# Attentions of a conv-attention-experts chain put in another order, with one rounding on another engine and the output stored by tiles

## The chip, the cores and the metric

The kernel runs on 8 cores of one Trainium2 chip. Each core computes two of the sixteen images, alone: no core talks to another. The metric is the device time of the slowest core in microseconds.

## The reference, cut to what matters

An image of 96 channels and 16 by 16 positions goes through a row-wise gated recurrence, a group norm with two small reflections, and then, as 256 tokens of 96 channels, twice through attention and experts:

```python
t = t + attn(ln(t))      # 6 heads of 16, causal, softmax(q k^T * scale) v, then a projection
t = t + experts(ln(t))   # 4 experts, hidden 384, the best 2 of 4 by a softmax over 4 gate scores
t = t + attn(ln(t))      # the same shape, other weights
t = t + experts(ln(t))
# first layer: scale 1/sqrt(16) over the 256 tokens; second: scale 1/sqrt(96)
def experts(x):
    probs = softmax(x @ gate_w + gate_b)
    kept = probs * (among the two largest);  kept = kept / (sum(kept) + 1e-9)
    return sum_e kept[e] * (gelu(x @ w1[e] + b1[e]) @ w2[e] + b2[e])
```

The second attention is stated on blocks of tokens in the original layer; here it is applied to the 256 tokens of an image, like the first. All is float32.

## The kernel before, in words

Each core holds B = 2 images, called elements 0 and 1, each of 256 tokens in two tiles of 128 (HALF). The order of the work is written out by hand, one program per engine, and the engines meet at semaphores. An engine works its program strictly in order, so what stands behind a waiting instruction waits too. TensorE (block.tensor) does all products and transposes, ScalarE (block.scalar) the exponentials, gelus and most copies out of PSUM, VectorE (block.vector) norms, maxima, differences and sums, GpSimd only powers. SyncE issues the loads at the start and the stores at the end.

PSUM has eight banks, and each element owns four of them: own_bank(b, k). Which task uses which is set by small tables: TOK and GATE bank 0, V and PV bank 2, QK banks 1 to 3, SCORES pairs (0, 1), (2, 3), (0, 1) for the three pairs of heads, SHIFT and HEADS bank 3, HIDDEN of the experts banks 1 and 2.

A product of full precision is made of three products of rounded halves: high weights with high tokens, low weights with high tokens, high weights with low tokens. round_tokens (line 404, ScalarE) copies the transposed tokens rounded to xh, and split_tokens (line 1144, VectorE) subtracts to get the low part xl. Likewise round_qk (line 409, ScalarE) and split_qk (line 1149, VectorE) make the parts of queries and keys; neg_high keeps two slots for each element, and from the third pair on round_qk waits until the split of the pair two before is done.

One attention of one element goes: transpose_tokens; project_qk for three pairs of heads, the first of which waits for xh and then for xl; scores and reduce_scores (blocks' maxima) for each pair; make_shift and transpose_shift; copy_shift; shifted_scores, the scores once more with the maximum taken off; exp; project_v and copy_v; weighted_values in two halves of three heads; copy_pv, transpose_pv, normalise_heads, transpose_heads, copy_heads, project_heads; add_attention, norm_stats, a power on GpSimd (line 310) and norm_apply; then transpose_tokens for the experts. The work of the two elements is interleaved on TensorE. In layer 0 both attentions run together; in layer 1 element 0's attention begins while element 1 is still in the experts of layer 0, and lines 934 to 941 finish its scores at the boundary. keep_warm (line 512) multiplies a zero tile into a bank that is free, as filler.

The experts (lines 903 to 933) go through 12 blocks of hidden units: expert_hidden, gelu on ScalarE, expert_out, and VectorE adds each expert times its gate. At the end (lines 942 to 946) both tiles of an element are transposed into one bank, ScalarE copies them to out_sb (line 506) and SyncE stores the element (line 272).

Two places by their lines: the third pair of shifted scores of either element waits for that element's first two exponentials (line 733), since SCORES gives it the banks of the first pair; and seven products of keep_warm (line 896) stand ahead of the transposes of element 0's tokens for the experts.

## Time and profile before

| | us |
|---|---|
| runs shown | 153.65, 153.68, 162.05; median 153.68 |
| the profiled execution's own time | 153.77 |
| its span on the slowest core (core 3) | 152.0 |
| spans of the eight cores | 150.6 to 152.0 |
| TensorE busy | 142.6 (94%) |
| VectorE busy | 92.9 (61%) |
| ScalarE busy | 82.3 (54%) |
| GpSimd busy | 19.9 (13%) |

The span is from the first to the last instruction of the slowest core; the execution's own time holds also what lies around it. Busy time is the time in which an engine had an instruction of the program in work; TensorE's products are pipelined, so a busy TensorE is not one at its peak, and filler counts as busy. In the rows below times are from the start of the span in microseconds. Rows of TensorE list products that begin one after another on one line together, with their count.

### The profile page before, as it was taken

The numbers are of one execution on the slowest core, as the hardware profiler recorded it, in microseconds if no ns is written. First come the engines' busy times: TensorE is split into PE (matmuls) and PEld (weight loads), VectorE is DVE, ScalarE is ACT, GpSimd is POOL, SyncE is SP. The second block draws the span as 40 slices with busy tenths as digits, with TensorE's granted clock in tenths as the row PEclk, the third lists the DMA queues.
The fourth block names the chain that finished last, engine by engine and source line by source line (L and its number), as shares of the span: only waits on it lengthen the run. The fifth ranks groups of instructions, "written<-read, shape, count | busy, mean of one in ns | idle before, by whom it ended". The sixth has DMA issues, their size and how long they took to land.

```text
span 152.0 us, 3843 instructions; the slowest of 8 cores (150.6 to 152.0 us)
## 1 busy us (share of the span) xinstructions
PE 142.6 (94%) x1509; PEld 117.9 (78%) x1509; DVE 92.9 (61%) x366; ACT 82.3 (54%) x225; POOL 19.9 (13%) x40
## 2 busy tenths in 40 slices
PE   6999899999789799999999999999999899999991
PEld 5667567778466478876789999988677678999990
DVE  3147887877778769743238857796277413853711
ACT  3033556675477375747545545856662754564541
POOL 7612000000001300001040141000000104014000
PEclk9999999999999999999999999999999999999998
DMA  5999950000000000000000000000000000000001
GB/s 142 204 299 306 335 192 0 6 0 4 0 4 2 0 0 0 4 0 4 0 0 0 4 0 2 0 4 2 0 0 4 0 0 0 4 0 0 4 0 52
DMA packets 1377, 6.01 MB, mean 40 GB/s; under 512 B 176, under 2 KB 400, under 8 KB 1104
## 3 DMA queue, kind: packets, MB, share of 16 engines
q1 hardware_dynamic: 1200, 5.54, 12.2%
q10 hardware_dynamic: 160, 0.23, 0.7%
q8 instruction: 12, 0.20, 0.5%
q14 instruction: 5, 0.04, 0.1%
HBM read 5.57 MB, written 0.20 MB: 38 GB/s over the span
## 4 chain that ended last, share of the span: by engine, by line
PE 73%; DVE 16%; ACT 5%; issue 3%; POOL 0%; DVEq 0%
PE psum L832 13%; PE psum L515 13%; PE psum L813 5%; PE psum L767 4%; PE psum L817 4%; PE psum L814 4%; DVE i_cell L1074 2%; PE psum L742 2%; PE psum L676 2%; PE psum L680 2%; PE psum L758 2%; ACT cell_tanh L366 2%; PE psum L706 2%; PE psum L751 2%; DVE i_kept L1071 2%
## 5 line engine op out<-in xcount | busy, mean ns | idle before, releaser
L515 PE MATMUL psum<-idle 128*128 128x512 f32 (+1 forms) x113 | 36.5, 446 | 1.2 <-DVE idle L954 1.2
L448 ACT ACTIVATE act_h<-psum,ffn_w 128x256 f32<-128x256 f32 x48 | 22.5, 473 | 18.1 <-PE psum L817 18.1
L832 PE MATMUL psum<-ffn_w,act_h 128*128 128x96 f32 x192 | 27.9, 271 | 0.0
L832 PEld LDWEIGHTS psum<-ffn_w,act_h 128*128 128x128 f32 x192 | 25.0, 191 | 0.1
L515 PEld LDWEIGHTS psum<-idle 128*128 128x128 f32 x113 | 20.7, 205 | 5.0 <-DVE idle L954 1.2
L813 PE MATMUL psum<-xh,w_high 128*128 128x256 f32 x48 | 17.3, 361 | 0.2
L817 PE MATMUL psum<-xl,w_high 128*128 128x256 f32 x48 | 13.8, 288 | 0.0
L310 POOL TENSOR_TENSOR ln_rstd<-ln_var,half_neg 128x2 f32<-128x2 f32 x8 | 5.6, 698 | 61.1 <-DVE ln_var L1136 61.0
L814 PE MATMUL psum<-xh,w_low 128*128 128x256 f32 x48 | 13.5, 280 | 0.0
L416 ACT ACTIVATE neg_high<-psum,const 112x256 fp32r<-112x256 f32 x24 | 9.8, 472 | 4.9 <-PE psum L680 4.8
L431 ACT ACTIVATE probs_T<-psum 128x384 f32<-128x384 f32 x24 | 10.1, 492 | 3.9 <-PE psum L758 3.9
L1159 DVE TENSOR_REDUCE blk_max<-psum 128x6 f32<-128x768 f32 x12 | 11.3, 953 | 1.2 <-PE psum L715 1.0
L548 PEld LDWEIGHTS psum<-hid,lstm_w 112*48 112x48 f32 x120 | 5.6, 123 | 8.0 <-DVE hid L1086 6.9
L1240 DVE SCALAR_TENSOR_TENSOR tok<-psum,gate,tok 128x96 f32<-128x96 f32 x28 | 7.6, 313 | 5.7 <-PE psum L832 5.4
L1152 DVE TENSOR_TENSOR qk_split<-psum,neg_high 112x512 fp32r<-112x512 f32 x12 | 8.3, 690 | 4.2 <-ACT neg_high L416 4.0
L358 ACT ACTIVATE zero_gf<-psum 112x32 f32<-112x32 f32 x16 | 3.2, 199 | 13.4 <-PE psum L551 9.3
L813 PEld LDWEIGHTS psum<-xh,w_high 128*128 128x128 f32 x48 | 9.2, 191 | 1.5 <-issue 1.4
L817 PEld LDWEIGHTS psum<-xl,w_high 128*128 128x128 f32 x48 | 9.0, 188 | 0.3
L814 PEld LDWEIGHTS psum<-xh,w_low 128*128 128x128 f32 x48 | 9.2, 191 | 0.0
L316 POOL TENSOR_TENSOR g_exp<-euler,g_diff 128x8 f32<-128x8 f32 x4 | 6.5, 1636 | 19.3 <-DVE g_diff L1203 19.3
L548 PE MATMUL psum<-hid,lstm_w 112*48 112x32 f32 x120 | 6.9, 212 | 2.2 <-DVE hid L1088 2.0
L366 ACT ACTIVATE cell_tanh<-i_cell 48x32 f32<-48x32 f32 x16 | 3.6, 227 | 7.5 <-DVE i_cell L1074 7.5
(177 smaller groups left out, 308.6 us busy)
## 6 DMA issues: line engine op xcount, KB each, us to landing
ffn_w<-in_ffn SPq DMA_DIRECT2D x2, 1544.0 KB, 16.4
att_w<-in_att SPq DMA_DIRECT2D x2, 432.0 KB, 11.9
const<-in_const SPq DMA_DIRECT2D x1, 761.5 KB, 8.4
lstm_w<-in_lstm SPq DMA_DIRECT2D x1, 252.4 KB, 6.9
lstm_w<-in_lstm SPq DMA_DIRECT2D x1, 252.0 KB, 3.8
image<-in_x ACTq DMA_DIRECT2D x1, 192.0 KB, 4.0
out<-out_sb SPq DMA_DIRECT2D x2, 96.0 KB, 1.7
vecs<-in_vecs ACTq DMA_DIRECT2D x1, 34.0 KB, 6.7
```

The source lines that it names most:

```text
L416: last = nc.scalar.activation(neg_high[:, b, j % 2, a, :], own_bank(b, QK[j])[0:GM, a * T:(a + 1) * T], ACT.Copy, scale=neg)
L431: nc.scalar.activation(probs_T[:, b, h, :], own_bank(b, SCORES[h // 2][h % 2])[:, 0:3 * HALF], ACT.Exp, scale=QK_SCALE[l]).then_inc(exp_do ...
L448: nc.scalar.activation(act_h[:, b, i % 3, :], own_bank(b, HIDDEN[i % 2])[:, 0:T], ACT.Gelu, bias=part(ffn_w[l], FFN_AT, "b1")[:, i:i + 1]) ...
L515: mm(bank[at][:, 0:n], idle[:, 0:HALF], idle[:, 0:n], start=True, stop=True)
L548: mm(gate_out(r, q), ws[:, 1, q, :], hid[:, r, :, 2:W + 2], start=False, stop=False, skip_group_check=True)
L813: mm(out, w1_high[l][:, w], xh[:, cols], start=True, stop=False)
L814: mm(out, w1_low[l][:, w], xh[:, cols], start=False, stop=False)
L817: mm(out, w1_high[l][:, w], xl[:, cols], start=False, stop=True).then_inc(h_mm[b], 1)
L832: last = mm(out[:, t, :], act_h[:, b, i % 3, t * HALF:(t + 1) * HALF], part(ffn_w[l], FFN_AT, "w2")[:, i * C:(i + 1) * C], start=False, st ...
L1152: tt(qk_split[:, b, j, :, :].rearrange("p a t -> p (a t)"), own_bank(b, QK[j])[0:GM, :], neg_high[:, b, j % 2, :, :].rearrange("p a t -> p ...
L1159: nc.vector.tensor_reduce(blk_max[:, b, 2 * j:2 * j + 2, :], pair, AX.X, ALU.max).then_inc(s_max[b], 1)
L1240: last = stt((last_tok if final else tok)[:, at, :], out[:, t, :], gate_scalar[:, at, e, :], tok[:, at, :], ALU.mult, ALU.add)
```

## The change

It has six parts.

1. The projections of queries and keys (project_qk): for the first pair all four products with the high tokens go ahead of the wait for the low tokens. Query and key halves share a bank, and only the first product there has the start flag. neg_high gets a third slot for each element, and round_qk waits only for the split of the layer before.
2. The first attention: the transposes of the shift go ahead of element 0's value products (and copy_shift ahead of copy_v on ScalarE), the transposes of element 0's weighted values ahead of element 1's value products, and copy_heads after the first exponential of element 1 instead of the second.
3. The layer boundary and the second attention: the transposes of element 1's tokens go ahead of element 0's third pair of shifted scores; the first half of element 0's weighted values goes ahead of element 1's projections; two filler products are gone (one at the boundary, one behind transpose_pv).
4. The third pair of shifted scores of element 1 is put in banks 1 and 2 of element 0 (shifted_bank). It waits for element 0's exponentials and its copied weighted values instead of element 1's first two exponentials. The filler ahead of the tokens' transposes is six products into bank 0 instead of seven into bank 2, and a wait for all exponentials of element 1 stands before the next two.
5. The tokens of the experts' first element are rounded by VectorE (round_here) instead of ScalarE.
6. The last element is put out by tiles: VectorE signals after each tile, TensorE transposes each into its own bank, ScalarE copies each, SyncE stores the first and ScalarE's queue the second.

```diff
-        neg_high = sb("neg_high", [GM, B, 2, 2, T], F32R)
+        neg_high = sb("neg_high", [GM, B, NJ, 2, T], F32R)
...
+        def shifted_bank(b, j, a):
+            return own_bank(0, HIDDEN[a]) if b and j == NJ - 1 else own_bank(b, SCORES[j][a])
...
-            for b in range(B):
-                sp.wait_ge(outT_copied, b + 1)
-                sp.dma_start(out_d[b], out_sb[:, b, :]).then_inc(stored, 16)
-            sp.wait_ge(stored, 16 * B)
+            sp.wait_ge(outT_copied, 1)
+            sp.dma_start(out_d[0], out_sb[:, 0, :]).then_inc(stored, 16)
+            sp.wait_ge(outT_copied, 2)
+            sp.dma_start(out_d[B - 1][:, 0:HALF], out_sb[:, B - 1, 0:HALF]).then_inc(stored, 16)
+            sp.wait_ge(stored, 16 * (B - 1 + TB))
...
+                if e >= NJ:
+                    act.wait_ge(qk_done[b], e - NJ + 1)
                 act.wait_ge(qk_mm[b], e + 1)
-                if e >= 2:
-                    act.wait_ge(qk_done[b], e - 1)
...
+                    copy_shift(l, 0)
                     copy_v(l, 0)
-                    copy_shift(l, 0)
...
-                    if l == 0 and h == 1:
+                    if l == 0 and h == 0:
                         copy_heads(l, 0)
                 load_table(2 * l + 2, ACT.Gelu)
-                round_tokens(2 * l + 1, 0)
...
+            for t in range(TB):
+                act.wait_ge(outT_mm, 2 + t)
+                nc.scalar.activation(out_sb[:, B - 1, t * HALF:(t + 1) * HALF], own_bank(B - 1, OUT_LAST[t])[0:C, 0:HALF],
+                                     ACT.Copy).then_inc(outT_copied, 1)
+            act.wait_ge(outT_copied, 1 + TB)
+            act.dma_start(out_d[B - 1][:, HALF:T], out_sb[:, B - 1, HALF:T]).then_inc(stored, 16)
...
+                of_high(0)
+                if j == 0:
+                    of_high(1)
+                    pe.wait_ge(xl_done[b], 2 * l + 1)
+                of_low(0)
+                if j:
+                    of_high(1)
+                of_low(1).then_inc(qk_mm[b], 1)
...
-                if j == 2:
+                if j == 2 and b == 0:
                     pe.wait_ge(exp_done[b], NH * l + 2)
+                if j == 2 and b:
+                    pe.wait_ge(exp_done[0], NH * (l + 1))
+                    pe.wait_ge(pv_copied[0], l + 1)
...
+                    transpose_shift(l, 0)
                     project_v(l, 0)
-                    transpose_shift(l, 0)
...
                     transpose_shift(l, 1)
+                    transpose_pv(l, 0)
                     project_v(l, 1)
-                    transpose_pv(l, 0)
...
                 else:
+                    weighted_values(l, 0, 0)
                     for j in range(NJ):
                         project_qk(l, 1, j)
-                    weighted_values(l, 0, 0)
                     scores(l, 1, 0)
                     weighted_values(l, 0, 1)
                     scores(l, 1, 1)
                     transpose_pv(l, 0)
-                    keep_warm(HIDDEN[0], 1)
...
-                keep_warm(HIDDEN[1], 7)
+                keep_warm(TOK, 6)
                 transpose_tokens(2 * l + 1, 0)
+                pe.wait_ge(exp_done[1], NH * (l + 1))
                 keep_warm(HIDDEN[1], 2)
...
                     keep_warm(NBANKS + HIDDEN[1], 2)
+                    transpose_tokens(2 * l + 2, 1)
                     shifted_scores(l + 1, 0, 2)
-                    transpose_tokens(2 * l + 2, 1)
-                    keep_warm(NBANKS + HIDDEN[1], 1)
...
+            for t in range(TB):
+                pe.wait_ge(y_added[B - 1], NE * LAYERS + t)
+                tr(own_bank(B - 1, OUT_LAST[t])[0:C, 0:HALF], last_tok[:, TB * (B - 1) + t, :], ident).then_inc(outT_mm, 1)
...
+            def round_here(n, b):
+
+                dve.wait_ge(xT_mm[b], n + 1)
+                copy(xh[0:C, b * T:(b + 1) * T], own_bank(b, TOK)[0:C, 0:T]).then_inc(xh_done[b], 1)
...
+                    if final and b == B - 1 and t == 0:
+                        last.then_inc(y_added[b], 1)
...
                 norm_apply(first + 1, 0)
+                round_here(first + 1, 0)
                 split_tokens(first + 1, 0)
```

## Rows read from the trace of the kernel before

**Rows 1.** The page: the span.

```profile
span 152.0 us, 3843 instructions; the slowest of 8 cores (150.6 to 152.0 us)
```

**Rows 2.** Busy time by stretch, experts of layer 0 (stretch; busy by engine; clock; DMA).

```profile
74.50:104.40 29.90, 29.83 (x264) 28.29 (x265) 20.98 (x79) 16.82 (x37) 4.66 (x4) 1.00 0.00 1
```

**Rows 3.** Timeline of TensorE, the start (start, duration, engine, line, what, count, idle before).

```profile
1.19 5.49 PE L515 MATMUL psum<-idle 128*128 128x256 f32 x13 [1.19 <-DVE idle L954]
```

**Rows 4.** Timeline of VectorE, a copy and a subtraction out of PSUM.

```profile
36.65 0.18 DVE L1004 COPY map_sum<-psum 96x32 f32<-96x32 f32 x1
...
51.97 0.42 DVE L1147 TENSOR_TENSOR xl<-psum,xh 96x256 fp32r<-96x256 f32 x1
```

**Rows 5.** Timeline, first attention, element 0's shift.

```profile
59.92 0.16 DVE L1167 TENSOR_TENSOR shift<-blk_max 128x6 f32<-128x6 f32 x1
...
60.78 0.53 PE L724 MATMUL psum<-const,shift 128*128 128x128 f32 x3
```

**Rows 6.** Timeline, first attention, weighted values to projected heads.

```profile
66.17 0.59 ACT L436 ACTIVATE pv_sb<-psum 96x512 f32<-96x512 f32 x1 [1.02 <-PE psum L767]
...
67.04 0.53 PE L777 MATMUL psum<-const,pv_sb 96*128 96x96 f32 x4
...
68.35 0.42 PE L783 MATMUL psum<-const,heads 128*96 128x128 f32 x2
...
69.19 0.38 ACT L441 ACTIVATE heads_T<-psum 96x256 f32<-96x256 f32 x1
...
69.63 0.69 PE L789 MATMUL psum<-att_w,heads_T 97*128 97x96 f32 x4
```

**Rows 7.** Timeline, end of the first attention.

```profile
71.85 1.88 PE L515 MATMUL psum<-idle 128*128 128x512 f32 x7
...
72.45 0.57 DVE L1141 TENSOR_SCALAR ln_x<-tok,ln_mv,ln_rstd 128x96 f32<-128x96 f32 x2 [0.81 <-POOL ln_rstd L310]
...
73.57 0.38 PE L665 MATMUL psum<-const,ln_x 128*96 128x128 f32 x2
...
73.99 0.38 ACT L407 ACTIVATE xh<-psum 96x256 fp32r<-96x256 f32 x1 [0.43 <-PE psum L665]
```

**Rows 8.** Timeline, layer boundary and start of the second attention.

```profile
106.78 0.57 DVE L1141 TENSOR_SCALAR ln_x<-tok,ln_mv,ln_rstd 128x96 f32<-128x96 f32 x2 [0.81 <-POOL ln_rstd L310]
...
107.78 0.42 PE L665 MATMUL psum<-const,ln_x 128*96 128x128 f32 x2
...
108.67 0.38 PE L676 MATMUL psum<-xh,qkv_high 128*112 128x256 f32 x1 [0.24 <-ACT xh L407]
...
109.89 2.49 ACT L416 ACTIVATE neg_high<-psum,const 112x256 fp32r<-112x256 f32 x6 [0.51 <-PE psum L680]
...
111.18 0.85 PE L767 MATMUL psum<-probs_T,vals 128*32 128x256 f32 x12
...
112.42 0.69 DVE L1152 TENSOR_TENSOR qk_split<-psum,neg_high 112x512 fp32r<-112x512 f32 x1 [0.24 <-ACT neg_high L416]
```

**Rows 9.** Timeline, end of the second attention.

```profile
118.69 1.64 ACT L431 ACTIVATE probs_T<-psum 128x384 f32<-128x384 f32 x4 [0.75 <-PE psum L758]
...
119.70 0.39 PE L742 MATMUL psum<-qk_split 48*128 48x256 f32 x2 [0.41 <-ACT probs_T L431]
...
119.98 0.57 DVE L1141 TENSOR_SCALAR ln_x<-tok,ln_mv,ln_rstd 128x96 f32<-128x96 f32 x2 [0.81 <-POOL ln_rstd L310]
...
120.53 0.85 PE L767 MATMUL psum<-probs_T,vals 128*32 128x256 f32 x12
...
123.04 0.38 PE L665 MATMUL psum<-const,ln_x 128*96 128x128 f32 x2
```

**Rows 10.** Timeline, the store.

```profile
148.38 0.54 DVE L1240 SCALAR_TENSOR_TENSOR last_tok<-psum,gate,tok 128x96 f32<-128x96 f32 x2 [1.27 <-PE psum L832]
...
148.98 0.42 PE L945 MATMUL psum<-const,last_tok 128*96 128x128 f32 x2 [0.49 <-DVE last_tok L1240]
149.44 0.38 ACT L506 ACTIVATE out_sb<-psum 96x256 f32<-96x256 f32 x1 [0.53 <-PE psum L945]
```

More of the change, by code:

```diff
@@ L259, in build @@
         OUT = 1
+        OUT_LAST = (1, 2)
         @block.sync
@@ L503, in _ @@
                             round_tokens(2 * l + 2, 1)
[L504 to L506 removed]
+            act.wait_ge(outT_mm, 1)
+            nc.scalar.activation(out_sb[:, 0, :], own_bank(0, OUT)[0:C, 0:T], ACT.Copy).then_inc(outT_copied, 1)
+            for t in range(TB):
[4 more added lines that the diff above has]
+            act.dma_start(out_d[B - 1][:, HALF:T], out_sb[:, B - 1, HALF:T]).then_inc(stored, 16)
         @block.tensor
@@ L672, in project_qk, with of_high, of_low @@
                     pe.wait_ge(xh_done[b], 2 * l + 1)
-                for a in range(2):
-                    w = slice((a * NJ + j) * GM, (a * NJ + j + 1) * GM)
-                    out = own_bank(b, QK[j])[0:GM, a * T:(a + 1) * T]
-                    mm(out, qkv_high[l][:, w], xh[:, cols], start=True, stop=False)
-                    mm(out, qkv_low[l][:, w], xh[:, cols], start=False, stop=False)
-                    if j == 0 and a == 0:
-                        pe.wait_ge(xl_done[b], 2 * l + 1)
-                    last = mm(out, qkv_high[l][:, w], xl[:, cols], start=False, stop=True)
-                last.then_inc(qk_mm[b], 1)
+                w = [slice((a * NJ + j) * GM, (a * NJ + j + 1) * GM) for a in range(2)]
+                out = [own_bank(b, QK[j])[0:GM, a * T:(a + 1) * T] for a in range(2)]
+                def of_high(a):
+                    mm(out[a], qkv_high[l][:, w[a]], xh[:, cols], start=a == 0, stop=False, skip_group_check=True)
+                    mm(out[a], qkv_low[l][:, w[a]], xh[:, cols], start=False, stop=False, skip_group_check=True)
+                def of_low(a):
+                    return mm(out[a], qkv_high[l][:, w[a]], xl[:, cols], start=False, stop=True, skip_group_check=True)
+                of_high(0)
[6 more added lines that the diff above has]
+                of_low(1).then_inc(qk_mm[b], 1)
             def project_v(l, b):
@@ L731, in shifted_scores @@
                     pe.wait_ge(v_copied[b], l + 1)
-                if j == 2:
+                if j == 2 and b == 0:
                     pe.wait_ge(exp_done[b], NH * l + 2)
+                if j == 2 and b:
+                    pe.wait_ge(exp_done[0], NH * (l + 1))
+                    pe.wait_ge(pv_copied[0], l + 1)
                 def half(a, c):
                     return qk_split[G1 * a:G1 * a + KR, b, j, c, :]
-                out = [own_bank(b, SCORES[j][a]) for a in range(2)]
+                out = [shifted_bank(b, j, a) for a in range(2)]
                 if j == 1:
@@ L938, in _ @@
                     keep_warm(NBANKS + HIDDEN[1], 2)
+                    transpose_tokens(2 * l + 2, 1)
                     shifted_scores(l + 1, 0, 2)
-                    transpose_tokens(2 * l + 2, 1)
-                    keep_warm(NBANKS + HIDDEN[1], 1)
-            for b in range(B):
-                pe.wait_ge(y_added[b], NE * LAYERS)
-                for t in range(TB):
-                    last = tr(own_bank(b, OUT)[0:C, t * HALF:(t + 1) * HALF], last_tok[:, TB * b + t, :], ident)
-                last.then_inc(outT_mm, 1)
+            pe.wait_ge(y_added[0], NE * LAYERS)
+            for t in range(TB):
+                last = tr(own_bank(0, OUT)[0:C, t * HALF:(t + 1) * HALF], last_tok[:, t, :], ident)
+            last.then_inc(outT_mm, 1)
+            for t in range(TB):
+                pe.wait_ge(y_added[B - 1], NE * LAYERS + t)
+                tr(own_bank(B - 1, OUT_LAST[t])[0:C, 0:HALF], last_tok[:, TB * (B - 1) + t, :], ident).then_inc(outT_mm, 1)
         @block.vector
@@ L1152, in split_qk @@
                 tt(qk_split[:, b, j, :, :].rearrange("p a t -> p (a t)"), own_bank(b, QK[j])[0:GM, :],
-                   neg_high[:, b, j % 2, :, :].rearrange("p a t -> p (a t)").bitcast(F32), ALU.add).then_inc(qk_done[b], 1)
+                   neg_high[:, b, j, :, :].rearrange("p a t -> p (a t)").bitcast(F32), ALU.add).then_inc(qk_done[b], 1)
             def reduce_scores(l, b, j):
```

7 lines of the change are left out of this document (2 added, 5 removed).

## The prediction

> **What bounds the kernel now.** I read the page first, then busy time by stretch, then the order of instructions in the three places that the change touches. The span of 152.0 us [rows 1] is the slowest core's. In the experts of the first layer TensorE is busy for 29.83 of 29.90 us, at the full clock [rows 2]; the second layer's experts have the same pattern. A change that hands these stretches their input earlier moves them whole. So the question is how much sooner three points come: the first product of each layer's experts, and the last store. In between, each attention is a chain that hops over TensorE, ScalarE, VectorE and GpSimd for element 0, while TensorE does element 1's work and runs products on a zero tile (line 515) as filler.
>
> **First attention, its start.** Two more products now stand ahead of the wait for the low part of the tokens, which VectorE ends at 52.39 [rows 4]. TensorE is waiting there, so I take 0.1 us off, an estimate of one product's place; bounds 0 and 0.2, as two products are moved. A third slot of `neg_high` takes a wait of the third rounding off ScalarE, but VectorE's order (splits, then maxima, then the shift) is the chain, so I cost it at nothing here. The shift is ready at 60.08 and its transposes stand at 60.78, behind the value products [rows 5]. Moved ahead of them they start at about 60.05, and the value products, put behind, fill the time in which ScalarE copies the shift; before, the scores waited for that copy. I take 0.25 off at the copy of the weighted values: it ends at 66.51 instead of 66.76 [rows 6]. Bounds: 0 (VectorE gives no earlier shift) and 0.4.
>
> **First attention, its middle.** The transposes of the weighted values stood at 67.04, behind element 1's value products [rows 6]; ahead of them they start at 66.55, but TensorE then idles for nearly half a microsecond until the copy ends, and those products, some 0.7 us, stand in front of the next step. From these transposes to those of the heads took 1.31 us, of which about 0.15 was a wait for VectorE. After: 66.55 + 1.31 - 0.15 + 0.7 = 68.41 against 68.35. So the gain is used up here. One exponential fewer stands ahead of the copy of the heads: the transposes would end at 68.8, one exponential (0.41, [rows 9]: 1.64 for four) is out of the way by about 69.0, so the copy starts 0.2 before its 69.19, and the projection of the heads 0.17 before its 69.63, as far as TensorE has finished the second pair by then.
>
> **First attention, its end.** The normalised tokens are ready at 73.02, but their transposes stand at 73.57, behind seven filler products that began at 71.85 [rows 7]: 1.72 / 7 = 0.25 each. Six remain. With the 0.17, TensorE arrives at 73.57 - 0.17 - 0.24 = 73.16; the tokens are ready at 72.85, so TensorE is still the later. The transposes gain 0.41.
>
> The rounding goes from ScalarE (0.38, [rows 7]) to VectorE. No row has that copy there. The nearest rows: a copy of 32 columns out of PSUM took 0.18, a subtraction of 256 columns 0.42 [rows 4]. Lower bound 0.30 (two columns in the time of one), upper 0.42; I take 0.41, as both rows read PSUM. That costs 0.03. The split behind it is on the same engine and starts about as soon as it did after ScalarE. Of ScalarE's table load, nothing depends on it any more until the first gelu.
>
> The Trainium skill, "VectorE: DVE Perf Modes", section "Why PSUM operands drop a tier", says that a PSUM source leaves VectorE one element per cycle for fp32; by it the 0.41 stands, without it the rounding would be 0.08 shorter than on ScalarE in each layer.
>
> Sum for the first layer's experts: -0.41 + 0.03 = **-0.38**. Bounds: -0.05 (the filler product alone, the rest lost in the middle) and -0.65 (TensorE arrives as soon as the tokens are ready).
>
> **Layer boundary.** Element 1's tokens are ready at 107.35 [rows 8]; their transposes stood at 107.78, behind element 0's third pair, and now start at 107.41, so the rounded tokens come 0.37 earlier, at about 108.25. But TensorE then runs the third pair (0.83 as in [rows 9], from 119.70 to 120.53) and the first weighted values (0.78 from 111.18), which are moved ahead of the projections: 107.41 + 0.2 + 0.83 + 0.8 = 109.25 or somewhat later. The projections began at 108.67 and had to wait once more for the low part. So ScalarE's first rounding comes at about 110.35 instead of 109.89, 0.46 later. The six roundings took 2.49; I put the wait for a slot among them, which the third slot removes, at 0.2 (an estimate); the last split then ends 0.46 - 0.2 = 0.26 after its 113.11. The scores are less late than that, since the weighted values no longer stand ahead of them and one filler product is gone. VectorE's maxima, the shift and the projection of the heads follow the splits. I take **+0.10**. Bounds: -0.35 (the earlier tokens count in full) and +0.45 (the late projections do).
>
> **Second attention, its end.** The third pair of shifted scores of element 1 stood at 119.70, when the second exponential had ended [rows 9]. In the other element's banks it needs only work long done and follows the second pair at once, about 0.55 sooner. The weighted values behind it need the third exponential, of four from 118.69 to 120.33 the third ends near 119.94; with the hand-over they start at 120.09 instead of 120.53, -0.44. One filler product less, -0.24: the transposes come 0.68 before 123.04. Their input is ready at 120.55, so nothing else holds them. Rounding on VectorE +0.03. Together **-0.65**; bounds -0.85 and -0.24. The new wait in front of two filler products, for the last exponential, is met: the fifth and sixth end near 121.2, the fillers stand after 122.
>
> **Store.** VectorE's last two adds run from 148.38 to 148.92, the transposes at 148.98, ScalarE's copy from 149.44 to 149.82 [rows 10]. By tiles, the first half's add ends near 148.70, its transposes and half copy run beside the second add, and the second half copy ends near 149.6. The store of that half goes from ScalarE's own queue. **-0.20**; bounds -0.3 and +0.1 (an issue on ScalarE that lands later).
>
> The buffer and the group flag of the projections add no instruction.
>
> **Sum.** -0.38 + 0.10 - 0.65 - 0.20 = -1.13. The profiled execution took 153.77, its span and 1.8 around it, 0.09 above the median of 153.68. 153.77 - 1.13 = 152.64; I forecast **152.6**.
>
> **Rivals.** *The waits come back.* The half microsecond of waiting at the weighted values' transposes and the projections put off by 0.46 at the boundary are paid in full, and only the end of the second attention and the store stay: 153.77 + 0.45 - 0.65 - 0.20 = 153.4; up to 153.8 with less at the store. For it: at both places TensorE is put ahead of its input. Against it: both are followed by places where TensorE waited anyway.
>
> *More comes.* The first tokens arrive as soon as they are normalised (-0.65), the boundary keeps its earlier tokens (-0.35), the rest as summed: 153.77 - 0.65 - 0.35 - 0.65 - 0.2 = 151.9, at best 151.3. For it: TensorE, not the chain, is the later at the end of both attentions. Against: the projections are visibly put behind 1.6 us of other work.
>
> *The bank move trades one wait for another.* If the third pair waits for the copy of element 0's weighted values, or the experts for the last exponential, -0.44 is lost: 153.1. The copies are long done by the order of the trace, so I hold it unlikely.
>
> *The clock falls.* Fillers are removed in three places and TensorE newly idles about half a microsecond in two. At the program's start 13 filler products, two of them half as wide, took 5.49, so 5.49 / 12 = 0.46 for a whole one against 0.25 later [rows 3, 7]: that is the lower of the two levels, 1.2 GHz against 2.4. If the clock fell at the boundary, where tokens are awaited with less filler than before, and came back only after as long as those products took, some 5.5 us would run at the lower level, and 5.5 * (1 - 0.25 / 0.46) = 2.5 us are lost: 153.77 - 1.1 + 2.5 = 155.2; with a second fall in the first attention 157.7. It decides if the new gaps are enough to lose the level. Against it: gaps of 0.4 us and more are there now, and the level held at 1.00.
>
> The Trainium skill, "TensorE: Matmul & The Clock Gate", section "What's actually happening", says the throttled state is the default and activity releases it, which speaks against taking fillers out; no row here shows how much can be taken.
>
> **Chances.** Forecast (152.0 to 153.2) 0.65; the waits come back 0.17; more comes 0.08; banks trade a wait 0.04; the clock 0.06. The range 151.7 to 153.8 leaves out the clock case, half of the better case and a tenth between the edges of the others: 0.18 or so. About 2% (3.1 us) is what a measurement of this kernel can tell from no change. Faster by more would need 150.6, under the best case: 0.02. Slower by more needs 156.8, two falls of the clock: 0.03. Within: 0.95.
>
> **What would show it.** The first product of the experts (line 813 before) 0.4 earlier in the first layer and about 0.9 in the second; transposes of the tokens directly behind six fillers, with VectorE's copy near 0.41 behind them; the weighted values' transposes near 66.55 after an idle TensorE; the first rounding of the second attention later than 109.5; no wait between second and third pair at 119. The forecast is wrong if the second layer's experts start less than 0.3 or over 1.5 us earlier, or if filler products take 0.42 anywhere after the start.

## The result and the profile after

The changed kernel takes **152.53 us** (152.35 to 152.72, four executions) against 153.69 for the kernel before on the same chip: a ratio of 0.9926, with a 95% interval of 0.9906 to 0.9945. Of the four executions of the kernel before one took 162.05 us, 5% more than the others, and the ratio leaves it out. The gain is clear of the noise, and it is under the 2% at which a single measurement tells a kernel from no change. The profiled execution took 152.56, 1.21 less than the profiled execution before; the forecast was 1.13 less. The page of the slowest core begins with its span and, per engine, busy time, share and instructions; it answers to [rows 1].

```profile
span 150.8 us, 3835 instructions; the slowest of 8 cores (149.3 to 150.8 us)
...
PE 141.1 (94%) x1505; PEld 117.1 (78%) x1505; DVE 93.5 (62%) x368; ACT 81.5 (54%) x224; POOL 19.9 (13%) x40
```

When a core begins its first projection is partly chance: it varies by 1.3 us between the cores of one execution, and the slowest core is the one that began late. So I cut the traces of all eight cores at the same instructions and took the median of each piece. A piece measured this way comes out the same within 0.03 us in the kernels below that leave it alone; the one exception is the layer boundary, which three of them shorten by 0.16 to 0.17 without touching its order (explained at the three memsets).

| piece (us, median of eight cores) | before | after | difference | forecast |
|---|---|---|---|---|
| first attention: first projection product to transposes of tokens | 21.50 | 21.22 | -0.28 | -0.41 |
| from there to first product of layer 0's experts | 0.94 | 0.98 | +0.04 | +0.03 |
| experts of layer 0, up to output product 64 (counted from 0) | 18.87 | 18.86 | -0.01 | 0 |
| experts of layer 0, from there to the last | 10.71 | 10.50 | -0.21 | 0 |
| layer boundary: to the second projection of heads | 13.14 | 13.42 | +0.28 | +0.10 |
| second attention's end: to first product of layer 1's experts | 6.73 | 6.01 | -0.72 | -0.65 |
| experts of layer 1 | 24.01 | 24.00 | -0.01 | 0 |
| last output product to the end | 3.95 | 3.63 | -0.32 | -0.20 |
| sum of these | 99.85 | 98.62 | -1.23 | -1.13 |

The sum is close, yet it hides misses of both signs. The **first attention**, in the timeline of TensorE, ScalarE and VectorE (start, duration, engine, line, what, count, idle time before and what ended it); the lines answer to [rows 5 to 7]:

```profile
60.02 0.55 PE L743 MATMUL psum<-const,shift 128*128 128x128 f32 x3
...
65.85 0.59 ACT L442 ACTIVATE pv_sb<-psum 96x512 f32<-96x512 f32 x1 [1.03 <-PE psum L789]
...
66.49 0.55 PE L799 MATMUL psum<-const,pv_sb 96*128 96x96 f32 x4 [0.23 <-ACT pv_sb L442]
...
68.43 0.42 PE L805 MATMUL psum<-const,heads 128*96 128x128 f32 x2
...
69.29 0.39 PE L780 MATMUL psum<-shift_T,neg_sel 64*128 64x384 f32 x2
69.61 0.69 PE L811 MATMUL psum<-att_w,heads_T 97*128 97x96 f32 x4
...
71.82 1.68 PE L525 MATMUL psum<-idle 128*128 128x512 f32 x6
73.34 0.38 PE L675 MATMUL psum<-const,ln_x 128*96 128x128 f32 x2
...
73.75 0.42 DVE L1170 CAST xh<-psum 96x256 fp32r<-96x256 f32 x1 [0.75 <-PE psum L675]
```

The copy of the weighted values starts at 65.85 instead of 66.17. The transposes follow at 66.49 after an idle 0.23, the value products stand behind them, and the transposes of the heads come at 68.43, where they came at 68.35: the whole lead is gone. TensorE's idle time ahead of the transposes, put at nearly half a microsecond, was 0.23. Six fillers stand before the transposes of the tokens instead of seven, and VectorE's rounding takes 0.42.

The **layer boundary** and the start of the second attention, the same view, against [rows 8]:

```profile
104.06 0.71 DVE L1268 SCALAR_TENSOR_TENSOR tok<-psum,gate,tok 128x96 f32<-128x96 f32 x2 [0.56 <-PE psum L854]
...
107.15 0.42 PE L675 MATMUL psum<-const,ln_x 128*96 128x128 f32 x2 [0.55 <-DVE ln_x L1164]
...
107.61 0.38 ACT L413 ACTIVATE xh<-psum 96x256 fp32r<-96x256 f32 x1 [0.63 <-PE psum L675]
...
108.33 0.85 PE L789 MATMUL psum<-probs_T,vals 128*32 128x256 f32 x12
109.11 0.38 PE L687 MATMUL psum<-xh,qkv_high 128*112 128x256 f32 x1
...
110.18 2.30 ACT L422 ACTIVATE neg_high<-psum,const 112x256 fp32r<-112x256 f32 x6 [0.87 <-PE psum L691]
```

The experts of layer 0 end 0.42 earlier in this trace, so all that stands still relative to them is 0.42 earlier too. ScalarE's first rounding is not: 110.18 against 109.89. The rounded tokens are ready at 107.99, yet the projections start at 109.11, behind the third pair and the weighted values: they wait for their turn on TensorE, not for their input. ScalarE's six roundings take 2.30 instead of 2.49.

The **end of the second attention**, against [rows 9]:

```profile
118.55 2.40 ACT L437 ACTIVATE probs_T<-psum 128x384 f32<-128x384 f32 x6 [0.75 <-PE psum L780]
...
118.98 0.28 PE L764 MATMUL psum<-qk_split 48*128 48x256 f32 x2
...
119.86 0.85 PE L789 MATMUL psum<-probs_T,vals 128*32 128x256 f32 x12
120.64 1.66 PE L525 MATMUL psum<-idle 128*128 128x512 f32 x6
122.13 0.38 PE L675 MATMUL psum<-const,ln_x 128*96 128x128 f32 x2
```

The third pair of shifted scores follows at 118.98 with no wait, all six exponentials are one unbroken run, and the weighted values start at 119.86.

The **store**, against [rows 10], with the rows of the last transfers from the list of DMA issues (tile, queue, count, size of each, time from issue to landing):

```profile
147.50 0.54 DVE L1268 SCALAR_TENSOR_TENSOR last_tok<-psum,gate,tok 128x96 f32<-128x96 f32 x2 [1.27 <-PE psum L854]
...
148.23 0.50 ACT L513 ACTIVATE out_sb<-psum 96x128 f32<-96x128 f32 x2 [0.19 <-PE psum L969]
```

```profile
out<-out_sb SPq DMA_DIRECT2D x1, 96.0 KB, 1.7
out<-out_sb SPq DMA_DIRECT2D x1, 48.0 KB, 1.6
out<-out_sb ACTq DMA_DIRECT2D x1, 48.0 KB, 1.6
```

From the start of VectorE's last two adds to the end of the last copy it is 1.23 us; before it was 1.44.

### The profile page after: what moved, and what is told of

It is laid out like the page before. It is cut to its first block, busy times and chain, and to the rows that moved or that the text cites. A ratio compares the mean times of both kernels' runs of the same rounds, so it can differ in the third digit from the quotient of the medians.

```text
span 150.8 us, 3835 instructions; the slowest of 8 cores (149.3 to 150.8 us)
## 1 busy us (share of the span) xinstructions
PE 141.1 (94%) x1505; PEld 117.1 (78%) x1505; DVE 93.5 (62%) x368; ACT 81.5 (54%) x224; POOL 19.9 (13%) x40
## 2 busy tenths in 40 slices
DMA packets 1489, 6.01 MB, mean 40 GB/s; under 512 B 192, under 2 KB 512, under 8 KB 1216
## 4 chain that ended last, share of the span: by engine, by line
PE 64%; DVE 23%; ACT 7%; issue 4%; POOL 1%; DVEq 0%; ACTq 0%
PE psum L854 13%; PE psum L525 11%; PE psum L835 5%; PE psum L839 4%; PE psum L836 4%; PE psum L789 4%; DVE blk_max L1187 3%; ACT neg_high L422 3%; DVE i_cell L1097 2%; ACT cell_tanh L372 2%; DVE i_kept L1094 2%; PE psum L764 2%; DVE qk_split L1180 1%; PE psum L675 1%; DVE hid L1109 1%
## 5 line engine op out<-in xcount | busy, mean ns | idle before, releaser
L525 PE MATMUL psum<-idle 128*128 128x512 f32 (+1 forms) x109 | 35.1, 446 | 1.2 <-DVE idle L977 1.2
L525 PEld LDWEIGHTS psum<-idle 128*128 128x128 f32 x109 | 19.9, 205 | 5.0 <-DVE idle L977 1.2
```

The source lines that it names most:

```text
L525: mm(bank[at][:, 0:n], idle[:, 0:HALF], idle[:, 0:n], start=True, stop=True)
```

## The experiments

Twelve kernels, each the changed kernel with one thing altered unless it says otherwise. "Piece" is a row of the table above. Those without an interval were measured in one execution; as the slowest core's start varies by more than most of these effects, they are judged by the pieces, not by the total.

**The order of the products.** The projections go back to finishing the queries' half before the keys' half.

```
-of_high(0)
-if j == 0:
-    of_high(1)
-    pe.wait_ge(xl_done[b], 2 * l + 1)
-of_low(0)
-if j:
-    of_high(1)
-of_low(1).then_inc(qk_mm[b], 1)
+for a in range(2):
...
+    mm(out, qkv_high[l][:, w], xh[:, cols], start=True, stop=False)
+    mm(out, qkv_low[l][:, w], xh[:, cols], start=False, stop=False)
+    if j == 0 and a == 0:
+        pe.wait_ge(xl_done[b], 2 * l + 1)
+    last = mm(out, qkv_high[l][:, w], xl[:, cols], start=False, stop=True)
+last.then_inc(qk_mm[b], 1)
```

> The changed kernel with the projections' products in the old order (query high, low, then the wait for the low tokens). Intervals are medians over the eight cores. Theory, the wait in the experts: the second attention's first projection of element 0 lies inside the experts of layer 0, and its wait for the low tokens stalled TensorE there. Then the stretch from the 64th to the last expert product of layer 0 grows from 10.50 back to 10.71, and from the first projection to the transposes of the tokens in the first attention by 0 to 0.1, since two fillers' worth of slack is not there. Rival, gates: that stretch became shorter because the experts' first block came earlier against VectorE's work; then it stays at 10.50.

Measured 152.45. The late piece of the experts goes back to 10.70, the value of before (10.71); the first attention takes 21.36, 0.14 more. The timeline of TensorE inside layer 0's experts, first with the old order, then in the changed kernel:

```profile
93.40 0.28 PE L687 MATMUL psum<-xh,qkv_low 128*112 128x256 f32 x1
93.64 0.37 PE L690 MATMUL psum<-xl,qkv_high 128*112 128x256 f32 x1
93.85 0.28 PE L686 MATMUL psum<-xh,qkv_high 128*112 128x256 f32 x1
```

```profile
93.85 0.28 PE L687 MATMUL psum<-xh,qkv_high 128*112 128x256 f32 x1
93.97 0.28 PE L688 MATMUL psum<-xh,qkv_low 128*112 128x256 f32 x1
94.09 0.40 PE L691 MATMUL psum<-xl,qkv_high 128*112 128x256 f32 x2
```

Products of this shape follow each other at 0.12 us. With the old order the one that needs the low part of the tokens comes 0.24 after its predecessor and the next again 0.21 after it; in the changed kernel all are 0.12 apart. VectorE's split of the tokens ends at 93.59 in the first of these traces, so a projection of element 0 for the next layer stands inside the experts' stretch and waited there for VectorE: the reordering is worth 0.20 there and 0.14 in the first attention.

This kernel also shows what the third slot of `neg_high` does. Up to the second pair of scores of the first attention, it differs from the kernel before in that slot alone. The timeline of ScalarE, the six roundings of element 0 in the kernel before and in this one:

```profile
53.21 2.50 ACT L416 ACTIVATE neg_high<-psum,const 112x256 fp32r<-112x256 f32 x6 [0.47 <-PE psum L680]
```

```profile
52.75 2.30 ACT L422 ACTIVATE neg_high<-psum,const 112x256 fp32r<-112x256 f32 x6 [0.46 <-PE psum L690]
```

Counted from the first projection product (medians of the cores), VectorE's third split ends at 4.14 instead of 4.35, and the second pair of scores, which waits for it, starts on TensorE at 4.32 instead of 4.40.

**Element 0's weighted values behind element 1's projections again.**

```
-weighted_values(l, 0, 0)
 for j in range(NJ):
     project_qk(l, 1, j)
+weighted_values(l, 0, 0)
```

> The changed kernel with element 0's first weighted values again behind element 1's projections in the second attention. Theory, the late projections: what the boundary lost, 0.28 from the last expert product of layer 0 to the projected heads of element 0 (13.14 before, 13.42 after), is TensorE's 0.78 of weighted values in front of the projections; roundings, splits and maxima follow them. Without them in front this interval falls to about 12.9 to 13.0, and the kernel gains 0.4 to 0.5. Rival, a full TensorE: the weighted values only move to another place where TensorE is the bound, and the interval stays at 13.4, or VectorE's maxima hold it at 13.3.

Measured 152.79, on a slowest core that began its first projection 0.8 us later than the slowest core of the changed kernel; the median span of the cores falls from 150.11 to 149.24, of which 0.27 is an earlier start. The boundary takes 12.94: 0.48 less than in the changed kernel and 0.20 less than before. Timeline of TensorE and ScalarE:

```profile
108.32 0.38 ACT L413 ACTIVATE xh<-psum 96x256 fp32r<-96x256 f32 x1 [0.63 <-PE psum L675]
...
109.05 0.37 PE L687 MATMUL psum<-xh,qkv_high 128*112 128x256 f32 x1
...
110.11 2.30 ACT L422 ACTIVATE neg_high<-psum,const 112x256 fp32r<-112x256 f32 x6
```

The rounding now stands 2.25 us after the transposes of the tokens (107.86 in this trace); in the changed kernel it is 3.03 (107.15 to 110.18). The rounded tokens are ready at 108.70, while TensorE runs the third pair, and the projections follow that pair at once. Moving the weighted values ahead of the projections is the part of the change that costs at the boundary.

**ScalarE rounds the first element's tokens, as before.**

```
 load_table(2 * l + 2, ACT.Gelu)
+round_tokens(2 * l + 1, 0)
...
-round_here(first + 1, 0)
```

> The changed kernel with the tokens of the experts' first element rounded by ScalarE again, behind its table load. Theory, the fillers hold the transposes: in both attentions six fillers stand ahead of the transposes and the table load is over by the time these end (122.47 against 122.51 in the second), so the rounding on ScalarE costs nothing and is 0.04 shorter; from the transposes to the experts' first product 0.98 becomes 0.94 in layer 0, and from projected heads to experts in layer 1 stays 6.0 within 0.06. Rival, the table load was the bound: layer 1's interval grows by 0.2 or more.

Measured 166.82: core 1 had TensorE's granted clock at 0.50 from 21.66 to 59.20 us, in the recurrence, ahead of anything altered, and that time says nothing of the edit. On the other cores the pieces from the transposes to the experts are 0.04 shorter in both layers (0.94 and 5.97), as forecast. The boundary is 13.26, 0.16 shorter, which no theory of mine had.

**The third pair of shifted scores in the element's own banks.**

```
-return own_bank(0, HIDDEN[a]) if b and j == NJ - 1 else own_bank(b, SCORES[j][a])
+return own_bank(b, SCORES[j][a])
...
-if j == 2 and b == 0:
+if j == 2:
     pe.wait_ge(exp_done[b], NH * l + 2)
-if j == 2 and b:
-    pe.wait_ge(exp_done[0], NH * (l + 1))
-    pe.wait_ge(pv_copied[0], l + 1)
```

> The changed kernel with element 1's third pair of shifted scores in its own banks and waiting for its own first two exponentials, as before. Theory, the exponentials' wait: from projected heads to the experts of layer 1, 6.01 grows by 0.4 to 0.5 (of 0.72 gained there; the rest is the filler), and the first attention by nothing. Rival, the filler alone: the third pair moved nothing that counts, the interval stays within 0.1 of 6.01.

Measured 153.09; the second attention's end takes 6.56, 0.54 more, and no other piece moves by more than 0.01. The timeline of TensorE shows the wait back in its place:

```profile
119.56 0.39 PE L761 MATMUL psum<-qk_split 48*128 48x256 f32 x2 [0.42 <-ACT probs_T L437]
...
120.38 0.85 PE L786 MATMUL psum<-probs_T,vals 128*32 128x256 f32 x12
```

**The transposes of the weighted values behind the value products again.**

```
-transpose_pv(l, 0)
 project_v(l, 1)
+transpose_pv(l, 0)
```

> The changed kernel with the transposes of element 0's weighted values behind element 1's value products again (first attention). Theory, nothing gained in the middle: the order of these two only moves the same work of TensorE, so from the first projection to the transposes of the tokens 21.22 changes by at most 0.15 either way; if anything it falls, since TensorE no longer idles half a microsecond for the copy. Rival, the chain of element 0: it is the bound and the interval grows by 0.3 to 0.5, the time by which the transposes came earlier.

Measured 152.42. Both expectations were wrong: the first attention takes 20.82, **0.40 less** than the changed kernel. Timeline of TensorE:

```profile
66.24 0.29 PE L708 MATMUL psum<-qkv_high,xh 128*128 128x96 f32 x1
...
66.92 0.53 PE L799 MATMUL psum<-const,pv_sb 96*128 96x96 f32 x4
...
69.42 0.69 PE L811 MATMUL psum<-att_w,heads_T 97*128 97x96 f32 x4
```

Counted from the first projection product (medians of the cores), the copy of the weighted values ends at 14.33 in both kernels. With the value products first, the transposes start at 14.60 instead of 14.39, 0.21 later, but the projection of the heads comes at 17.09 instead of 17.50. The value products are 0.7 us of work for which nothing is awaited; in the changed kernel they stand between the transposes and everything that follows, and the 0.23 in which TensorE waits for the copy is left empty.

**The last element stored as a whole.** Transposes, copy and store of the last element go back to one each.

```
+for b in range(B):
+    sp.wait_ge(outT_copied, b + 1)
+    sp.dma_start(out_d[b], out_sb[:, b, :]).then_inc(stored, 16)
...
+for b in range(B):
+    act.wait_ge(outT_mm, b + 1)
+    nc.scalar.activation(out_sb[:, b, :], own_bank(b, OUT)[0:C, 0:T], ACT.Copy).then_inc(outT_copied, 1)
...
```

> The changed kernel with the last element transposed, copied and stored whole, by SyncE. Theory: from the last expert product to the end of the span 3.63 goes back to 3.95, of which 0.2 is the earlier second copy and 0.13 the shorter way of a store of half the size. Rival, half of it is chance of the end: it goes to 3.8.

Measured 152.73; the last piece takes 3.95, as before the change, and nothing else moves. The smaller transfers and the second queue went back together, so this kernel does not part them.

**Five fillers in the first attention, none in the second.**

```
-keep_warm(TOK, 6)
+keep_warm(TOK, (5, 0)[l])
```

> The changed kernel with five fillers instead of six ahead of the tokens' transposes in the first attention and none in the second. Theory, the fillers hold the transposes: the tokens are ready 0.33 (first) and 1.7 (second) before their transposes start. So 0.23 off the first attention, and in the second the experts start 1.3 to 1.5 earlier, of which the first gelu, behind the table load, may take up to 0.3 back: 1.4 to 1.7 less than the changed kernel, about 151.0. Rival, the clock: without them the higher level is lost in the second attention (filler products of 0.42 or a granted clock below 0.97), and the time is 153 or more. Second rival, the table load: the first gelu is late and the experts wait, a gain under 0.8.

Measured 151.68. The first attention takes 20.98 (-0.23, one filler) and the second attention's end 4.56 (-1.45, six fillers at 0.24). No core lost the full clock in or behind the attentions. Timeline of TensorE, second attention's end:

```profile
120.36 0.85 PE L789 MATMUL psum<-probs_T,vals 128*32 128x256 f32 x12
121.14 0.42 PE L675 MATMUL psum<-const,ln_x 128*96 128x128 f32 x2
```

The transposes follow the weighted values directly, since their input was ready at about 120.9. So in the changed kernel all six fillers of the second attention are on the path.

**The same with ScalarE's rounding.** The edits of the third and the seventh kernel together.

> The same fillers (five and none) with the tokens of the experts' first element rounded by ScalarE, behind its table load. Theory: only without the fillers does it matter which engine rounds. ScalarE's table load ends near 122.4 in the second attention; the rounding ends 0.4 later, so from projected heads to experts of layer 1 the interval is 1.0 to 1.3 longer than with VectorE and the gain of the missing fillers there is all but gone. Rival, no tie to the table load: the two kernels agree within 0.1.

Measured 154.74. The second end takes 5.77, 1.21 more than with VectorE's rounding, as forecast: with no filler before the transposes, ScalarE's table load (1.28) is in front of the rounding, and TensorE waits for it. Timeline of ScalarE and TensorE:

```profile
120.54 1.28 ACT L340 ACT_TABLE_LOAD   x1
...
121.94 0.36 ACT L413 ACTIVATE xh<-psum 96x256 fp32r<-96x256 f32 x1
...
122.44 0.36 PE L836 MATMUL psum<-xh,w_high 128*128 128x256 f32 x1 [1.14 <-ACT xh L413]
```

That is the condition under which rounding on VectorE pays; behind six fillers it does not. The boundary is 13.26 again. The total is longer by something that the attentions of no kernel had shown so far. Busy time of core 3 by stretch (stretch; busy by engine; the granted clock of TensorE; DMA):

```profile
121.00:123.30 2.30, 1.16 (x9) 0.79 (x7) 0.42 (x1) 1.31 (x4) 0.00 (x0) 1.00 0.00 0
123.30:130.20 6.90, 6.90 (x40) 5.82 (x40) 1.46 (x9) 2.33 (x5) 1.64 (x1) 0.51 0.00 0
130.20:140.00 9.80, 9.80 (x89) 9.80 (x87) 5.68 (x27) 5.18 (x12) 0.89 (x2) 1.00 0.01 2
```

TensorE is idle for half of the 2.3 us before the fall, and then runs 6.9 us at the lower of the two levels, 1.2 GHz instead of 2.4. That core's experts take 26.88 instead of 24.01: 2.87 us lost. The clock rival of the prediction is real, one core in eight here.

**All fillers around both attentions left out.** The six in each attention, the pair behind the tokens' transposes in each, the pair ahead of the second attention's projection of the heads, and the pair at the boundary.

```
-keep_warm(HIDDEN[0], 2)
...
-keep_warm(TOK, 6)
...
-keep_warm(HIDDEN[1], 2)
...
-keep_warm(NBANKS + HIDDEN[1], 2)
```

> All fillers around both attentions are left out (six in each, and the three pairs at the layer boundary and before the second projections). Theory: the fillers do no work that anything needs, and each that stands ahead of the token transposes is only time; as with five and none (segment around the second attention's end 4.56 us against 6.01), the second end stays at about 4.5, the first attention falls from 21.22 to about 19.5 (six fillers of 0.24 us less), the boundary loses up to another 0.4, and the time is about 149.8. Rival, the clock: after the longer pauses of TensorE its granted clock falls to the lower level, as it did on one core from 123.39 to 130.22 us in the run with ScalarE's rounding, where the experts' stretch took 26.88 instead of 24.01; then the experts' stretch of one or both layers is 2 to 3 us longer on some or all cores and the time is 152 or more.

Measured 158.62 (158.57 to 159.0), ratio to the kernel before 1.0328 (1.0295 to 1.036). The rival held. Every core fell to the lower level at least once, seven of eight at the start of layer 0's experts (21.74 instead of 18.86 in the median), the eighth at the boundary; two fell again near 110 us, in the boundary's piece, and four at the end of the second attention. The stretches of core 1, and its TensorE before the fall:

```profile
72.00:74.40 2.40, 1.37 (x8) 1.05 (x9) 1.21 (x4) 0.99 (x3) 0.00 (x0) 0.95 0.03 7
74.40:80.00 5.60, 5.60 (x32) 4.52 (x33) 0.33 (x2) 1.77 (x4) 1.64 (x1) 0.50 0.00 0
```

```profile
72.43 0.42 PE L675 MATMUL psum<-const,ln_x 128*96 128x128 f32 x2 [1.16 <-DVE ln_x L1161]
73.45 0.36 PE L835 MATMUL psum<-xh,w_high 128*128 128x256 f32 x1 [0.60 <-DVE xh L1167]
```

TensorE had just been idle for 1.16 and 0.60 us. What a fall costs goes with its length: 2.88 us for 6.8 on most cores, 1.54 for 3.4 in the first fall of core 5. My figure of 19.5 for the first attention was wrong as well: it took 20.95, 0.03 under the 20.98 of the kernel with five fillers. Five fillers fit into the time in which the tokens are normalised; only the sixth is on the path.

**Three memsets more.** Nothing but three small instructions of VectorE at the program's start, into a tile that nothing reads.

```
+for k in range(3):
+    nc.vector.memset(spare[:, k:k + 1], 0.0)
```

> Three small memsets of VectorE into a tile that nothing reads are added at the start, where VectorE has nothing else to do. Theory: the pause of 0.155 us between VectorE's two additions at the layer boundary hangs on where those instructions stand in its instruction stream (414 recorded instructions with the pause, 412 without); moved by three, it is gone or elsewhere, the additions start 0.235 us apart instead of 0.39, and the boundary takes 13.26 us instead of 13.42. Rival: the pause comes from what runs beside the additions, and nothing there is changed: 0.39 apart and 13.42 as in the changed kernel. Everything else as in the changed kernel, the whole 152.3 to 152.7.

Measured 152.32; the boundary takes 13.25, 0.17 less than the changed kernel, and no other piece moves by more than 0.02. Timeline of VectorE:

```profile
103.93 0.54 DVE L1271 SCALAR_TENSOR_TENSOR tok<-psum,gate,tok 128x96 f32<-128x96 f32 x2 [0.56 <-PE psum L855]
```

The two adds that end layer 0's experts take 0.54 together, as the last two of the program do ([rows 10], and 147.50 above); in the changed kernel they took 0.71 on all eight cores. VectorE runs 366 counted instructions in the kernel before and in both kernels with ScalarE's rounding, 368 in the changed one, 371 here, and the pause is there with 368 alone. The three memsets change nothing near the boundary but where the additions stand in VectorE's stream, and that is enough to remove the pause. What happens at that place is not shown, but the traces hold a sign of it. A DMA transfer of instructions, 8 KB, starts 1.04 to 1.33 us after the first of the two additions on all eight cores of the changed kernel, 1.07 to 1.34 after it in the kernel before, and 2.8 us ahead of it with the three memsets; as only VectorE's instructions differ there, it goes with VectorE's stream. The Trainium skill, "Runtime: NRT & Kernel Launch", section "Instruction fetch mechanics", says that an engine's instructions are fetched in blocks and that crossing into the next block is mostly hidden; a crossing that is not hidden would look like this, and the transfer fits it, but no run here shows that the pause is the crossing.

**The transposes of the shift behind element 0's value products again.**

```
-transpose_shift(l, 0)
 project_v(l, 0)
+transpose_shift(l, 0)
```

with ScalarE's two copies in the same order.

> The transposes of the shift go back behind element 0's value products, and ScalarE's copies with them; the rest as in the changed kernel. Theory: in the changed kernel they run in a pause ahead of the value products and make the shifted scores start earlier; put back, the first attention takes 0.2 us more (21.4 instead of 21.22), half of what the early transposes of weighted values lose. Rival: they hold up the value products and with these the weighted values, so that the first attention gets shorter, 21.0 or less. The whole between 152.1 and 152.9.

Measured 152.62; the first attention takes 21.34, 0.13 more: the sign of the theory, two thirds of its size.

**Put together.** The weighted values of element 0 behind the projections, their transposes behind the value products, five fillers and none, and the three memsets.

> Put together: element 0's weighted values behind element 1's projections again, the transposes of weighted values behind the value products again, five fillers in the first attention and none in the second, and the three memsets at the start. Theory: the gains measured one by one lie on different stretches and add up: first attention 21.22 - 0.40 - 0.24 = 20.58, boundary 13.42 - 0.48 - 0.17 = 12.77, second end 4.56, the rest as in the changed kernel; the median span of the cores 147.4 instead of 150.1 and the time about 150.0 (149.6 to 150.7 with the chance of the slowest core's start). Rival: the clock. With none of the fillers every core had at least one stretch at the lower level, 2.9 us each; if five and none are already too few in this order, some core of most executions loses that and the median time is 152.5 or more.

Measured **149.81** (149.57 to 149.95, five executions); ratio to the kernel before **0.9737** (0.9721 to 0.9753). The pieces add up: first attention 20.57, boundary 12.79, second end 4.56, median span 147.80, where 20.58, 12.77, 4.56 and 147.4 were forecast; what is missing at the span is a start 0.55 later than in the changed kernel. None of the five executions had a core whose mean granted clock was under 0.996. Timeline of TensorE, the second attention's end:

```profile
118.64 0.85 PE L790 MATMUL psum<-probs_T,vals 128*32 128x256 f32 x12
119.42 0.42 PE L676 MATMUL psum<-const,ln_x 128*96 128x128 f32 x2
...
120.45 0.36 PE L836 MATMUL psum<-xh,w_high 128*128 128x256 f32 x1
```

The two fillers behind the transposes and short pauses are all that lies between the weighted values and the experts, and the level holds.

## Why the prediction was right, and where it was not

The forecast was 152.6, the median 152.53. By its steps:

- **First attention, its start.** Forecast 0.25 at the copy of the weighted values, measured 0.36 from the first projection product on (14.69 to 14.33). The two parts were sized 0.1 for the products' order and 0.15 for the shift; undone one by one they cost 0.14 and 0.13. The remaining 0.09 fits the third slot of `neg_high`, a term put at nothing because VectorE's order was held to be the chain: TensorE waits for the third split as well, and the slot brings the second pair of scores 0.08 earlier, as the first kernel's trace shows. No kernel without that slot alone was measured.
- **Its middle.** "The gain is used up here" held: 68.41 was forecast for the transposes of the heads, 68.43 measured. The step that failed is the next one: the projection of the heads was to come 0.17 earlier, "as far as TensorE has finished the second pair by then". It had not: the pair's last products stand at 69.29 and the projection at 69.61, 0.02 earlier in this trace, 0.05 in the median. The copy of the heads did come earlier (68.92 for 69.19) and gained nothing. What the prediction booked as zero was in truth a loss of 0.40 set against a gain, as the fifth kernel shows.
- **Its end.** One filler, 0.24 forecast and 0.23 measured; rounding +0.03 forecast, +0.04 measured (a copy of 0.42 where 0.41 was taken from the nearest row). Together -0.24 for the first layer's experts, against -0.38 forecast.
- **The experts move whole.** Wrong by 0.21. In [rows 2] TensorE is busy for 29.83 of 29.90 us, and I read that as a stretch with no wait in it. The wait was inside: a busy time with modelled ends covers a product that starts 0.24 after its neighbour instead of 0.12. The reordering of the products, which I weighed only at the start of the attention, was worth more here.
- **Layer boundary.** Forecast +0.10, measured +0.28, of which 0.17 is the pause that three memsets take away. Without it the term stands at +0.11. Its make-up is as told: tokens sooner, projections later behind the third pair and the weighted values. What the sum did not show is how lopsided it is: the weighted values alone cost 0.48, and without that move the boundary would have been a gain.
- **Second attention's end.** Forecast -0.65, measured -0.72. Filler -0.24 and rounding +0.04 (0.03 forecast); the bank move gave 0.54 where 0.44 was taken. The weighted values started at 119.86, directly behind the third exponential; the 0.15 of hand-over that I added for it was 0.05.
- **Store.** Forecast -0.20, measured -0.32. The copy ends 0.22 sooner (1.44 to 1.22 from VectorE's last two adds, medians of the cores), as reckoned. The rest is 0.10 between the copy's end and the end of the program (2.12 before, 2.02 after); a half-size transfer lands in 1.6 instead of 1.7, which would account for it, but the second queue came with it and the two were not parted.
- **The rivals.** The waits came back in part: 0.40 at the transposes is there, and the projections are later, but neither was paid in full because other moves paid for them. The clock held in the changed kernel, and "decides if the new gaps are enough" was the right condition: with fewer fillers still, it fell. The price set for one fall, 2.5 us for 5.5 us at the lower level, was 2.9 for 6.8. The prediction's sentence from the Trainium skill's page on TensorE's clock ("TensorE: Matmul & The Clock Gate", section "What's actually happening"), that the throttled state is the default and activity releases it, agrees with the kernel without fillers, in which all eight cores lost the level.

So the total was met by luck: a gain that was overlooked (0.21 in the experts) and two that were under-sized (0.07 and 0.12) made up for a gain over-sized by 0.14 and a loss under-sized by 0.18. The pause, 0.17 of that loss, is an accident of where two additions stand, which no step of the prediction could have held. The signs that were named show the same: the first product of the experts came 0.24 earlier in layer 0, where 0.4 was named, and 0.90 earlier in layer 1, where about 0.9 was, by the same cancelling.

## What to carry to other kernels

When work whose input is ready and work that still waits compete for the next place on a busy engine, put the ready work first, even if the other is on the chain: the value products ahead of the transposes made these 0.21 later and the projection of the heads 0.41 earlier. When both are ready, the work on the chain goes first: the projections ahead of the weighted values were worth 0.48. A busy share near 100% does not prove that a stretch is free of waits; look at the distance between the starts of like products. Fillers have a price that can be read (0.24 each where they end after the awaited input) and a use that cannot be read from a trace in which the clock held; take them out one place at a time and time several executions.

## What was unexpected of the hardware

- VectorE paused 0.16 us between two additions on all eight cores in kernels with one count of instructions and not in kernels with another; three memsets at the start, into a tile that nothing reads, removed it.
- TensorE's granted clock fell on one core of eight after a stretch of 2.3 us in which the engine was busy for 1.16, and on every core somewhere once all fillers were out; a fall of 6.8 us cost about 2.9 us, one of 3.4 us 1.5. Which place it was differed from core to core with the same program.
